# Gelu stage and expert stage of a gated attention block as one program, with the first expert's weights split early

## What was changed

The Gelu, table and expert stages become one block, so that each engine goes from one to the next by semaphores alone. The SBUF tiles of the expert stage that would not fit beside those of the Gelu stage share its memory (`second_weights`, `rows_shared`, `slices_f`, `slices`), and both share PSUM. SP loads the weights of expert 0 at the head of the Gelu stage; ACT makes their high parts in the last three slices of batch period 0 and DVE their low parts in the first three of period 1. The first step always takes expert 0 and the first 256 rows of `xs`: the table gives expert 0 at least one step. SP's row load of the first step waits for the scatters and the zero rows, not for the table.

```diff
@@ gelu_phase, sync: after the first loads
+        A["expert_start"]["load_weights"](sp)
         for i in range(2, B + 2):
...
-            sp.wait_ge(stored, 16 * B)
@@ gelu_phase, gpsimd
             run(pool, period)
-            for k in range(2):
-                pool.wait_ge(scattered[k], scatters(B - 2 + k))
@@ gelu_phase, scalar, end of each slice
+                if i == 0 and s >= KF - 3:
+                    A["expert_start"]["high"](act, s - KF + 3)
@@ gelu_phase, vector, end of each slice
+                if i == 1 and s < 3:
+                    A["expert_start"]["low"](dve, s)
@@ expert_phase
+    def high_of_first(act, c):
+        act.wait_ge(raw_in[c], 16)
+        act.activation(w_hi[0][:, c], w_raw[:, c], ACT.Copy).then_inc(whi_made, 1)
+
+    def low_of_first(dve, c):
+        dve.wait_ge(whi_made, c + 1)
+        dve.tensor_tensor(w_lo[0][:, c], w_raw[:, c], w_hi[0][:, c].bitcast(F32),
+                          ALU.subtract).then_inc(wlo_made, 1)
+
+    def load_first_weights(sp):
+        for c in range(3):
+            sp.dma_start(w_raw[:, c], A["experts_w"][0, c]).then_inc(raw_in[c], 16)
+        sp.wait_ge(zeros_made, 1)
+        sp.dma_start(scratch["xs"][NE * CAP:NE * CAP + GR, :].rearrange("(t p) d -> p t d", p=P),
+                     zeros[:, :, :]).then_inc(padded, 16)
+        sp.dma_start(scratch["out"][T:T + GR, :].rearrange("(t p) d -> p t d", p=P),
+                     zeros[:, :, 0:D]).then_inc(padded, 16)
@@ table, DVE
-            step(dve.tensor_copy(counts_i[:, :], count))
-            step(dve.memset(zeros[:, :, :], 0.0))
+        dve.tensor_copy(counts_i[:, :], count).then_inc(counts_made, 1)
...
+        step(dve.tensor_scalar(need[:, 0:1], need[:, 0:1], 1.0, None, ALU.max))
@@ table, SP, behind the zero rows of the eight experts
-            sp.wait_ge(table_made, 1)
-            first = sp.value_load(table[0:1, 0, 0:1], min_val=0, max_val=NE - 1)
-            for c in range(3):
-                sp.dma_start(w_raw[:, c], A["experts_w"][bass.ds(first, 1), c]
-                             .rearrange("o p n -> (o p) n")).then_inc(raw_in[c], 16)
-            sp.wait_ge(padded, 16 * (NE + 2))
@@ experts, SP
+            if n == 0:
+                for m in range(2):
+                    sp.wait_ge(A["scattered"][m], 16 * 2 * QT * (B // 2))
+                sp.wait_ge(padded, 16 * (NE + 2))
+                load_rows(sp, 0, slice(0, GR))
+                sp.wait_ge(table_made, 1)
+                return
@@ experts, DVE and ACT, before the first step
-            for c in range(3):
-                lo_of_w(0, 0, c)
...
-            for c in range(3):
-                hi_of_w(0, 0, c)
@@ experts, POOL: the first add into `out`
+            else:
+                pool.wait_ge(A["out_stored"], 16 * B)
@@ build
-            gelu_phase(nc, phase, A, scratch)
-        with ExitStack() as phase:
-            expert_phase(nc, phase, A, scratch)
+            A["second_weights"] = tile("second_weights", [P, 12 * KD * S], F32R)
+            A["rows_shared"] = tile("rows_shared", [P, 3 * QT * D])
...
+            expert_start, expert_table, expert_loop = expert_phase(nc, phase, A, scratch)
+            A["expert_start"] = expert_start
+            gelu = gelu_phase(nc, phase, A, scratch)
+            with nc.Block() as block:
+                @block.sync
+                def _(sp):
+                    gelu[0](sp)
+                    expert_table["sync"](sp)
+                    expert_loop[0](sp)
...
```

More of the change, by code:

```diff
@@ L1004, in gelu_phase @@
     experts, running, first_row = A["experts"], A["running"], A["first_row"]
[L1005 to L1008, removed]
+    shared = A["second_weights"]
+    fi_hi, fi_lo = (shared[:, n * KD * F:(n + 1) * KD * F].rearrange("p (k f) -> p k f", k=KD)
+                    for n in range(2))
+    fo_hi, fo_lo = (shared[:, n * KD * F:(n + 1) * KD * F].rearrange("p (k d) -> p k d", k=KF)
+                    for n in range(2, 4))
     gate_hi = sb("gate_hi", [P, KD, NE], F32R)
@@ new lines, in gpsimd, with row, residual, base @@
+    def gpsimd(pool):
+        def row(name):
+            return rows[name][:, :].unsqueeze(1).to_broadcast([P, QT, D])
+        def residual(b):
+            pool.wait_ge(x2_in[b % 3], loads(b, 3))
+            pool.wait_ge(tr_in, b * KD + KD)
+            pool.tensor_tensor(x2_tok[:, b % 3], x2_tok[:, b % 3], row("fo_b"), ALU.add) \
+                .then_inc(res_made, 1)
+        def base(b):
+            pool.wait_ge(x_in[b % 2], loads(b, 2))
+            pool.tensor_tensor(x_tok[:, b % 2], x_tok[:, b % 2], row("fo_be"), ALU.add) \
+                .then_inc(base_made, 1)
+        def s_root_of(b):
+            pool.wait_ge(s_var_made, b + 1)
+            pool.tensor_tensor(s_rstd[:, :], s_var[:, :], neg_half[:, 0:QT], ALU.pow) \
+                .then_inc(s_root, 1)
+        def y_root_of(b):
+            pool.wait_ge(y_var_made, 2 * (b + 1))
+            pool.tensor_tensor(y_rstd[:, :, :].rearrange("p n q -> p (n q)"),
+                               y_var[:, :, :].rearrange("p n q -> p (n q)"), neg_half[:, :],
+                               ALU.pow).then_inc(y_root, 1)
+        def scatter(b):
+            k = b % 2
+            if b >= 2:
+                pool.wait_ge(scattered[k], scatters(b - 2))
+            pool.iota(hn_tok[:, k, :, ROW], pattern=[[1, QT]], base=b * S, channel_multiplier=QT,
+                      allow_small_or_imprecise_dtypes=True).then_inc(row_made, 1)
+            pool.wait_ge(row_made, b + 1)
+            pool.wait_ge(slots_made, b + 1)
+            for n in range(2 * QT):
+                pool.indirect_dma_start(
+                    out=scratch["xs"], in_=hn_tok[:, k, n % QT], in_offset=None,
+                    out_offset=bass.IndirectOffsetOnAxis(ap=slot_now[:, k, n:n + 1], axis=0)) \
+                    .then_inc(scattered[k], 16)
+        pool.memset(ones_sq[:, :], 1.0).then_inc(ones_made, 1)
+        pool.memset(before[:, :], 1.0).then_inc(ones_made, 1)
+        pool.memset(neg_half[:, :], -0.5).then_inc(ones_made, 1)
+        pool.wait_ge(ones_made, 3)
+        pool.affine_select(out=before[:, :], in_=before[:, :], compare_op=ALU.is_gt, fill=0.0,
+                           base=0, pattern=[[1, P]], channel_multiplier=-1).then_inc(ones_made, 1)
+        pool.iota(experts[:, :], pattern=[[1, NE]], base=0, channel_multiplier=0,
+                  allow_small_or_imprecise_dtypes=True).then_inc(iota_made, 1)
+        pool.wait_ge(iota_made, 1)
+        pool.tensor_scalar(first_row[:, :], experts[:, :], float(CAP), 0.0, ALU.mult, ALU.add) \
+            .then_inc(iota_made, 1)
+        pool.wait_ge(fo_hi_made, 1)
+        pool.tensor_tensor(fo_lo[:, :, :], fo_raw[:, :, :], fo_hi[:, :, :].bitcast(F32),
+                           ALU.subtract).then_inc(fo_lo_made, 1)
+        pool.wait_ge(rows_in, 16 * n_rows)
+        pool.wait_ge(tanh_made, 1)
+        for n in ("fo_g", "fo_be"):
+            pool.tensor_scalar(rows[n][:, :], rows[n][:, :], tanh_g[:, 0:1], 0.0, ALU.mult,
+                               ALU.add).then_inc(scaled, 1)
+        pool.wait_ge(scaled, 2)
+        def period(i, gelu, first, second, following):
+            for s in range(KF):
+                if gelu and s == 1:
+                    residual(i)
+                if first and s == 2:
+                    base(i - 1)
+                if first and s == 3:
+                    s_root_of(i - 1)
+                if gelu and s in POOL_LO:
+                    pool.wait_ge(in_hi_made, i * KF + s + 1)
+                    pool.tensor_tensor(in_lo[:, s % 4], gelu_out[:, s % 4],
+                                       in_hi[:, s % 4].bitcast(F32), ALU.subtract) \
+                        .then_inc(lo_pool, 1)
+                if first and s == 6:
+                    y_root_of(i - 1)
+                if second and s == 7:
+                    scatter(i - 2)
+        run(pool, period)
@@ new lines, in scalar, with high, high_in, high_hn @@
+    def scalar(act):
+        def high(dst, bank, done, ready, count, **scale):
+            act.wait_ge(ready, count)
+            act.activation(dst, ps[:, bank], ACT.Copy, **scale).then_inc(done, 1)
+        def high_in(b, mt):
+            high(a_hi[:, b % 2, mt], in_bank(b, mt), a_hi_made, tr_in, b * KD + mt + 1)
+        def high_hn(b, mt):
+            high(hn_hi[:, mt], BANK[f"hn{mt}"], hn_hi_made, tr_hn, b * KD + mt + 1,
+                 scale=rms_col[:, mt:mt + 1])
+        def output(b):
+            act.wait_ge(coef_step, 3 * (b + 1))
+            act.wait_ge(hn_made, (b + 1) * QT)
+            for qt in range(QT):
+                act.activation(x_tok[:, b % 2, qt], x_tok[:, b % 2, qt], ACT.Identity,
+                               bias=coef[:, 1, qt:qt + 1], scale=coef[:, 2, qt:qt + 1]) \
+                    .then_inc(out_made, 1)
+        act.wait_ge(A["gelu_weights_in"], 32)
+        act.activation(fi_hi[:, :, :], fi_raw[:, :, :], ACT.Copy).then_inc(fi_hi_made, 1)
+        high_in(0, 0)
```

(226 more changed lines are left out.)

1195 lines of the change are left out of this document (451 added, 744 removed).

## The program it belongs to

```python
x = x + tanh(g_xattn) * xattn(layernorm(x), ctx, ...)   # 8 batches of 512 tokens, 256 features, 16 heads
#   xattn: cross attention, self attention, then per token
#       inter = gelu(x @ fi_w + fi_b)                   # 256 -> 1024
#       x = layernorm(inter @ fo_w + fo_b + x) * fo_g + fo_be
x = x + tanh(g_ffn) * ffn(layernorm(x), ...)
#   ffn:
h = rms_weight * (x * rsqrt(mean(x * x) + 1e-6))
scores = softmax(h @ gate_w.T)                          # 8 experts
top_w, top_i = top_k(scores, 2); top_w /= sum(top_w)    # two experts per token
a, g = h @ w1[e].T, h @ w3[e].T                         # 256 -> 896, for each expert e
out = sum over the two experts of top_w * ((silu(a) * g) @ w2[e].T)
```

## Baseline

| | |
|---|---|
| time, median of 3 | 1944.75 us (1941.92 to 1945.41) |
| profiled execution | 1946.28 us, span 1944.3 us |
| mean granted TensorE clock | 0.953 |
| PE busy | 1776.3 us (91%) |
| DVE / ACT / POOL busy | 1392.8 / 1226.6 / 1191.6 us |
| 1060 to 1090 us (Gelu stage) | PE 29.53, DVE 26.26, ACT 15.63 us of 30, clock 1.00 |
| 1090 to 1120 us (Gelu stage) | PE 30.00, DVE 23.79, ACT 16.33 us of 30, clock 1.00 |
| 1280 to 1300 us | PE 0.64, DVE 4.03, ACT 0.00 us of 20, clock 0.50 |
| 1300 to 1320 us | PE 0.00, DVE 6.76, ACT 0.00 us of 20, clock 0.50 |
| 1320 to 1340 us | PE 6.83, DVE 7.20, ACT 8.47 us of 20, clock 0.52 |
| 1420 to 1920 us (expert stage) | PE 500.00, DVE 343.06, ACT 361.92 us of 500, clock 1.00 |

### Profiler output for the unedited kernel

One profiled execution on the slowest core, in us unless ns is written; L12 is line 12 of the kernel. 1 busy time (PEld: TensorE's weight loads), 2 busy tenths in 40 slices (PEclk: granted clock), 3 DMA queues, 4 the chain that ended last, 5 costly groups with the idle time before them and its releaser, 6 DMA issues. The chain is left out here.

```text
span 1944.3 us, 36358 instructions
## 1 busy us (share of the span) xinstructions
PE 1776.3 (91%) x12326; PEld 1318.7 (68%) x12326; DVE 1392.8 (72%) x2783; ACT 1226.6 (63%) x2315; POOL 1191.6 (61%) x1107
## 2 busy tenths in 40 slices
PE   3999999999999999999959999815999999999995
PEld 2555555555555555555428988715999999999995
DVE  4888887887888888888815877744666667667662
ACT  2377676776777777767735545405777777777773
POOL 5457554674656655544355566633787777788785
PEclk8799999998999999999988999857999999999998
DMA  6655665546656455565212222226766676667762
GB/s 175 141 114 96 141 141 117 131 104 109 140 126 140 107 125 105 130 137 111 49 68 74 82 74 85 77 84 232 227 213 217 214 227 217 224 205 226 227 215 31
DMA packets 125622, 275.07 MB, mean 141 GB/s; under 512 B 15843, under 2 KB 57955, under 8 KB 125053
## 3 DMA queue, kind: packets, MB, share of 16 engines
q1 hardware_dynamic: 109692, 251.14, 47.0%
q0 software_dynamic: 14304, 18.72, 4.8%
q10 hardware_dynamic: 1440, 2.89, 0.5%
HBM read 196.50 MB, written 75.92 MB: 140 GB/s over the span
## 5 line engine op out<-in xcount | busy, mean ns | idle before, releaser
L714 DVE TENSOR_REDUCE nz<-ps 128x1 f32<-128x512 f32 x1024 | 651.0, 684 | 166.9 <-PE ps L901 164.8
L627 ACT ACTIVATE spare<-ps 128x512 f32<-128x512 f32 x1024 | 571.3, 601 | 266.1 <-PE ps L911 262.0
L1825 POOL TENSOR_TENSOR u_lo<-u_f,u_hi 128x256 fp32r<-128x256 f32 x273 | 377.7, 1394 | 145.8 <-ACT u_hi L1859 144.5
L1931 PE MATMUL ps_e<-x_hi,we_hi 128*128 128x256 f32 x1092 | 312.7, 286 | 4.9 <-DVE we_lo L1745 4.9
L1931 PE MATMUL ps_e<-x_lo,we_hi 128*128 128x256 f32 x1092 | 305.5, 280 | 0.0
L1931 PE MATMUL ps_e<-x_hi,we_lo 128*128 128x256 f32 x1092 | 305.5, 280 | 0.0
L911 PEld LDWEIGHTS ps<-qst,kst 52*128 52x128 f32 x1024 | 101.7, 184 | 278.3 <-ACT spare L627 189.4
L901 PE MATMUL ps<-kst,qst 50*128 50x512 f32 x1024 | 262.5, 441 | 18.1 <-DMA qst<-parts_kept 11.2
L923 PE MATMUL ps<-spare,vaug 128*32 128x512 f32 x2048 | 274.5, 608 | 0.0
L911 PE MATMUL ps<-qst,kst 52*128 52x512 f32 x1024 | 269.0, 502 | 4.8 <-ACT spare L627 3.7
L1785 DVE TENSOR_TENSOR u_f<-ps_e,silu 128x256 f32<-128x256 f32 x273 | 115.1, 422 | 181.4 <-ACT silu L1890 179.4
(11 more groups left out here) (225 smaller groups left out, 3568.5 us busy)
## 6 DMA issues: line engine op xcount, KB each, us to landing
we_raw<-in_experts_w SPq DMA_DIRECT2D x117, 896.0 KB, 4.7
parts_kept<-parts SPq DMA_DIRECT2D x64, 512.0 KB, 4.4
kst<-parts_kept SPq DMA_DIRECT2D x192, 128.0 KB, 4.3
qst<-parts_kept SPq DMA_DIRECT2D x192, 128.0 KB, 5.0
x_raw<-xs SPq DMA_DIRECT2D x39, 259.0 KB, 2.8
maxima<-nsplit SPq DMA_DIRECT2D x64, 128.0 KB, 3.3
x<-sum_tok SPq DMA_DIRECT2D x16, 512.0 KB, 2.7
x_tok<-x SPq DMA_DIRECT2D x16, 512.0 KB, 4.0
```

What stands on the lines that cost most here:

```text
L627: act.activation(probs[:, e % 8], ps[:, score_bank(e, par)], ACT.Exp, scale=SCALE).then_inc(exp_made, 1)
L714: dve.tensor_reduce(nz[:, g % 2, place:place + 1], ps[:, max_bank(m, par)], AX.X, ALU.max, negate=True).then_inc(max_made, 1)
L1825: pool.tensor_tensor(u_lo[:, it], u_f[:, q % UPS], u_hi[:, it].bitcast(F32), ALU.subtract).then_inc(ulo_made, 1)
L1931: ins = pe.matmul(ps[:, q % UPS, c * GR:(c + 1) * GR], left, right, start=m == 0, stop=m == len(terms) - 1)
```

## Timing with the edit

Run time went down by 0.9%.

| | before | after |
|---|---|---|
| time, median of 8 | 1945.08 us (1941.92 to 1954.40) | 1929.79 us (1922.70 to 1935.60) |
| ratio to before | | 0.991, 95% interval 0.9891 to 0.9928 |
| span of the profiled execution | 1944.3 us | 1927.7 us |

What follows compares the result with a forecast made beforehand. No engine but a chain of waits bounds the handover: row load 20 us earlier plus about 3 us of weight wait give 23 us, perhaps 1 more, against 0 to 2 us added in Gelu; 1921 us predicted, range 1914 to 1929.

Steps and rivals of the forecast that it cites:

- The main cause, the shorter handover: Between last routing matmul and first expert matmul: a chain of waits shortens by 23 us, perhaps 1 more; faster 0.94.
- some 3 us of waiting for the split weights go: Between first rows' transposes and first expert matmul: of 5.8 us, the row split keeps about 3, the weight wait goes.
- the row load moves by 20 us: Before the first expert step: the row load is issued at about 1302 instead of 1322, 20 us earlier.
- an estimate of 6 us for the landing of the scatters: Behind the last scatter, issued by 1295.89: landing takes about 6 of the 7.4 us, so scatters are done near 1302.
- from the load to the transposes 6.2 us as before: From the first step's row load to its transposes: the stretch still takes 6.2 us.
- 0 to 2 us in the Gelu stage: Gelu stage: 5 us of added ACT work and 6 us of DVE cost 0 to 2 us, both having room.
- every microsecond by which the first expert matmul comes earlier is taken off the end: Expert stage: PE is full for 500 of 500 us, so an earlier start shortens the kernel by the same time.
- The strongest way to the other side: Gelu stage: early splits or late weights stall PE, half clock for two batches, ending near 1975 us; slower 0.03.

## Looking back

### Why the prediction was right in direction and mechanism, and 9 us too low

The prediction was 1921 us, 24 us under before, with a range of 1914 to 1929. The kernel took 1929.79 us, 15 us under before (ratio 0.991), a little above the range.

- *The main cause, the shorter handover, was right.* It was said that the time between the last routing and the first expert matmul is a chain of waits with no engine full, and that 23 us of it go. It went from 49.0 to 22.8 us, by 26.2. With the single program alone, the first weights still loaded behind the table and split behind the first rows, it was 31.5 us. So taking out the barriers and running the zero rows and the table beside the scatters brought 17.5 us, and loading and splitting the first weights early another 8.7. The forecast that some 3 us of waiting for the split weights go, between the transposes of the first rows and the first expert matmul, was right too: 5.8 us became 3.0.
- *The term "the row load moves by 20 us" was right to a tenth, in part by luck.* From the last slots to the row load 37.0 us became 17.0. The term rested on an estimate of 6 us for the landing of the scatters (POOL's indirect DMAs into `xs`), taken out of the 7.4 us that stood before between the last scatter and the table, and 6.1 us were measured. But in the kernel before, the scatters' last packet ends 1.1 us behind their last instruction, so most of the 7.4 us was not their landing. After the change the zero rows run beside the scatters, and the last packet ends 5.2 us behind (4.3 and 4.7 in two more traces, and 7.5 where the first weights were loaded late and ran beside them too). So the landing was put some 4 us too long (an estimate from these packets), and the overlap with the zero rows, which was taken as free, cost about as much.
- *The term "from the load to the transposes 6.2 us as before" was mis-sized.* It took 2.8 us. Before, the 2.75 MB of the first weights stood ahead of the rows in the same queue: the last of these three loads landed at 1327.53, the first rows at 1328.24. With the weights loaded late again it took 6.6 us. The prediction took a duration from a row without asking what else was in flight in it. This gave 3.4 us more than forecast.
- *The term "0 to 2 us in the Gelu stage" was mis-sized: 3.8 us.* It rested on PE being full there and DVE having room. DVE was at 26 of 30 us, and three low parts of 2.02 us each in one batch period pushed it to 28.1; one period later PE waited 3.0 us for it, and the granted clock of that stretch fell to 0.89. With the split moved into the idle gap ahead of the row load, where it needs 5.9 us of DVE, the stage took 260.1 us, against 261.0 before the change and 264.8 and 266.5 in two traces after it, and the handover stayed at 22.4 us. In a third trace with the early split PE waited the same 3.0 us, the clock of that stretch stayed at 1.00, and the stage took 262.8 us.
- *The step that failed was "every microsecond by which the first expert matmul comes earlier is taken off the end".* It holds only while the stage behind keeps its length, and the expert stage grew by 5.8 us, from 591.6 to 597.4 us at the same number of matmuls and full clock. The cause is where the change put the expert tiles in SBUF, to let them share memory with the Gelu stage: the kernel before with nothing changed but those addresses has the steps of after, 30.493 us for a pair of steps against 30.153, and takes 1.0044 times as long as before. The prediction saw the tiles move and gave that no term.
- *The strongest way to the other side* was a stall of PE in the Gelu stage from the early split, with half clock for two batches, ending near 1975 us. The mechanism was there, in small: the stretch of the stall ran at a clock of 0.89 (1.00 in another trace with the same stall), and the stage grew by 4 us, not 50.

Added up: -26.2 in the handover, +3.8 in the Gelu stage, +5.8 in the expert stage, and +0.1 for the rest give the 16.6 us between the two spans, but for 0.1 of rounding.

How the pace follows from the place is not settled. In the kernel before, moving two of the four weight tiles by 21504 bytes each, or the low part of the inner activations by 1024, left the pair at 30.153 us; moving both parts of the inner activations by 32 bytes made it 30.460. In the kernel after, moving the shared tiles by 32 bytes and the others by 64 made it 30.707. That TensorE's reads of its operands meet something was not shown: other engines write and read the moved tiles too, and the output tile moved along with the inner activations.

The Trainium skill, page "SBUF — State Buffer", section "SBUF: two separate sides", says that on the engines' side only the port pair that VectorE and GpSimd share causes contention, and that PE never waits on anyone. The runs neither bear that out nor refute it: PE shows no wait in the expert stage at either pace, and what sets the pace is open.

### What to carry to other kernels

Read the gain of a shorter chain from the stretch that changes, and then compare the length of every stretch behind it: an unchanged loop on a full engine can run at another pace when its tiles move, and a busy share of 100% hides it where the count of instructions in a window shows it. Transfers that are made to run side by side are not free: look at what each does to the other's landing. Put added work into the gap that the change itself leaves open, not into a stage whose second-busiest engine is at 88%. A transfer's duration read from a row holds only for what stood ahead of it in its queue.

### What the runs showed of the hardware

The pace of TensorE's matmul stream depends on where its tiles lie in SBUF, at full granted clock (2.4 GHz) and without a wait in the trace: the same 260 matmuls of two expert steps, eight of them transposes, took 30.153, 30.460, 30.493 or 30.707 us with different placings. Once the first steps are over, one placing repeats to 0.001 us within an execution, and in other executions and other programs. Most starts lie 113 to 114, 117 to 118 or 120 ns apart; the placings differ in how many of each there are. Before the change, groups of twelve up products behind the transposes take turns at 1.37 and 1.42 us (114 and 118 ns a matmul), and so do the six down products behind each; after it no such group is under 1.39 us. With the inner activations moved by 32 bytes, and the output tile behind them, the products that read neither slowed too (from each start to the next, the 84 up products of one of the two steps from 9.90 to 10.03 us, those of the other from 9.95 to 10.07). So the slower pace is not bound to the products that read a moved tile; how it reaches the others was not shown.

The landing of indirect DMAs depends on what runs beside them. The last packet of the last eight scatters ended 11.9 us behind the last slots in the five traces in which nothing ran beside them, 15.1 to 16.0 us in the four with the zero rows beside them, and 18.4 us with zero rows and weights; a packet took 123 ns on average in the first and 178 to 200 ns in the others.

The Trainium skill, page "TensorE: Matmul & The Clock Gate", section "Back-to-back issue gap", gives 262 cycles for a matmul of 256 columns by itself, and says that in a stream of weight loads and matmuls both set the spacing. An estimate from that page: 262 cycles at 2.4 GHz are 109 ns. The traces agree that the stream is slower than that: 30.153 us for 260 matmuls, transposes included, are 116 ns on average.
